# Scaling the bonus into its block matrix, moving one product to GpSimd, and weaving all instruction orders anew

### What is the reference?

```python
xn = _ln(x, ln1_w, ln1_b)
sx = _token_shift(xn, state[:, i1])
xxx = jnp.tanh((xn + sx * maa_x) @ maa_w1).reshape(b, l, 5, 1, 32)
xxx = jnp.matmul(xxx, maa_w2).reshape(b, l, 5, E)
x5 = xn[:, :, None] + sx[:, :, None] * (maa_stack + xxx)
w = jnp.exp(-jnp.exp(time_decay + jnp.tanh(x5[:, :, 1] @ decay_w1) @ decay_w2))
r, k, v = x5[:, :, 3] @ Wr.T, x5[:, :, 0] @ Wk.T, x5[:, :, 2] @ Wv.T   # then split into heads
g = jax.nn.silu(x5[:, :, 4] @ Wg.T)
u = faaaa[None, :, :, None]                     # the "bonus", per head and channel

def step(s, rkvw):
    r_t, k_t, v_t, w_t = rkvw
    a = k_t[:, :, :, None] * v_t[:, :, None, :]
    out = jnp.einsum('bhk,bhkd->bhd', r_t, u * a + s)
    return (a + w_t[:, :, :, None] * s, out)
```

### Which lines change?

The product r*u*k on VectorE becomes r*k on GpSimd, and u goes into the block matrix that TensorE multiplies it by: ScalarE makes two scaled copies of that matrix. A round's multiplication by r on GpSimd follows the new product. All four order strings are new. Among the differences: on VectorE the section z (the token mix that feeds the first low-rank product) now comes ahead of the context's statistics, and the statistics and the normalising both come ahead of the five low-rank outputs; on TensorE the five low-rank outputs are in one block, and one section of keys and values that stood ahead of the product for r comes after it; a section of part k now stands after VectorE's round 0 too. TensorE's sections of part k ahead of the first section of layer 1's attention are 23 as before. The last 13 sections of TensorE are unchanged.

```diff
--- before.py
+++ after.py
@@ -83,17 +83,17 @@
 
 TAKE = {
     "tensor":
-        "aaaaakaakkaaaaaakaarairekkrkkrererrrkkrkkrkerkskskkfkhfkkhfekhkffhfhhkfhkfhbbkkkkkkkbkkkkkkkbkkbkbbb"
-        "kfhkkkkfhfhkkkkkkkkkfkkkhkfhkkkkfkhkkqkklqkkplvqoplvqoqlpqvlpqlvpolvqpovlpovpovookkkkkfkhkkqkklqkkqp"
-        "lvlqoplvqopqlvplqpvolpvqovlpovpovoolfhlllllllllllll",
+        "aaaaakaaaaakkaaaaarkkrekkrarikrerrkkrkkrkrerksksekfehfkkhkfkkhkffhfhhfkhfhkbkkkkbkkkkkkkkkbkkbkbkbbb"
+        "kfkhkkkkkfkhfhkkkkkkkkfkhfhkkkkfkkhkkkkqkkqlqlpqlvqpolvqlpovlpovqpovlpqvolpkvopkvookkkkkkfhkkkqkqlql"
+        "plvqpolvpqolvpqovlpqovlpqvlpovopvoolfhlllllllllllll",
     "scalar":
-        "aaaaaaaakakiaesaekekssskfehkfhewfhexfhwkxbkxwbkbbbxwbwkxfhwxfkhxkfwhwkfhxwqxlqwpxlvwqpxvwkqlxwqlpwqv"
-        "plqvwpxllvpqxvlpxvpwxvwxkwfhxwqwxlqxwpqvwlqkxplvwqlpxqwlvpqlvpwxplvqxvlpvpxwvxxfhwllll",
+        "aaaaaasaaakeiakkiaeessskkfhefhkefhwxhfekxxwbkkwbbbbwbxxwwkxfhkwfhwfxhkxkfhwwxqwxqklqpwlqwvqlpxlvqpxv"
+        "lwplvxqpwvxplqvwxplvwpxvxkwxfhwwqxqlwxqlpvwlqpxkwvpqlxvplqwxvlwpqvpxlqvplwvxpvxxfhwllll",
     "vector":
-        "aaaeaaaaeaakarrrrrrrrrrkrrrrrrrrskasfkhffhhffhfhhkfhkbbbkbkbbbfkhfhfhkfhfkhkfhfhkllpllpvvlplplvplvlp"
-        "kvplvpvvlfhfhlklpllvlppvlplkpvlpvlpvlvpvvlfhfhllll",
+        "aaaaeeaaaaaarrkrrrrrrrrrkrrrrrkrsasfkhffhhffhfhhkfhkbbkbbkbbbkfhfhfkhfhkfhkfhfhkllpllplvplpvlkvlpvpv"
+        "lpvlpvvlfhfhklllplplvpklvplvplvplvpvlpvvlfhfhllll",
     "gpsimd":
-        "akkedaaarrrrerrrrsswewxwxwxxbbwwxxxwwllxwxwxwxwwxwwxxxwxwxllwxwxwwxwxwxwwxxxxwllwx",
+        "akkedaaarrrrrrrrresswexxwwxwxxbbwwxwxwllxwxwxwwwxxwxwxwxxwxllxwwwxxwwxwxwwxxxxllwwx",
 }
 
 
@@ -195,6 +195,7 @@
         inverse = sb("inverse", [P, ROWS])
         idle = sb("idle", [P, T])
         inverse_T = sb("inverse_T", [ROWS, P])
+        blocks_u = sb("blocks_u", [P, C, P])
         gvar = sb("gvar", [P, 2, L])
 
         xn3 = end.take(J, E)
@@ -332,6 +333,7 @@
         var_made = [[sem(f"variance_made_{n}_{j}") for j in range(J)] for n in range(NORMS)]
         rs_made = [[sem(f"inverse_deviation_made_{n}_{j}") for j in range(J)] for n in range(NORMS)]
         folded, fold_read = sem("values_folded"), sem("fold_read")
+        bonus_blocks_made = sem("bonus_blocks_made")
         HALVES = range(C)
         D = range(S)
         DVE_ADDS = (1, 3)
@@ -344,8 +346,8 @@
         GA = Steps(sem("gpsimd_a_steps"), [f"mix {i}" for i in range(MIX) if i not in DVE_ADDS])
         PR = Steps(sem("tensor_r_steps"), [f"spread {d}" for d in D[:Q + 2]] + ["collect 0"] + [f"spread {d}" for d in D[Q + 2:]]
                    + ["bonus", "collect 1"])
-        VR = Steps(sem("vector_r_steps"), ["ruk"] + [n for d in D for n in (f"kv {d}", f"scan {d}")] + ["bonus v"])
-        GR = Steps(sem("gpsimd_r_steps"), [f"read {d}" for d in D])
+        VR = Steps(sem("vector_r_steps"), [n for d in D for n in (f"kv {d}", f"scan {d}")] + ["bonus v"])
+        GR = Steps(sem("gpsimd_r_steps"), ["rk"] + [f"read {d}" for d in D])
         PS = Steps(sem("tensor_s_steps"), ["cen", "var"])
         AS = Steps(sem("scalar_s_steps"), ["row", "sq", "cen", "gn rs"])
         VS = Steps(sem("vector_s_steps"), ["att", "gn blocks"])
@@ -589,8 +591,10 @@
                     spread_values(d)
                 yield "bonus"
                 pe.wait_ge(VR.sem, VR.at(f"kv {S - 1}"))
-                for c in HALVES:
-                    last = mm(chan(R0)[:, c, :], blk, zr[:, c, :])
+                pe.wait_ge(GR.sem, GR.at("rk"))
+                pe.wait_ge(bonus_blocks_made, 1)
+                for c in HALVES:
+                    last = mm(chan(R0)[:, c, :], blocks_u[:, c, :], zr[:, c, :])
                 last.then_inc(PR.sem, PR.one("bonus"))
                 yield "collect 1"
                 collect(1)
@@ -1025,6 +1029,10 @@
                 act.wait_ge(folded, 1)
                 act.copy(wlo, ps[:, B1, 0:P])
                 act.activation(blo[:], ps[:, B1, P:P + 1], ACT.Identity, bias=col[:, BO0:BO0 + 1]).then_inc(fold_read, 1)
+                yield "bonus blocks"
+                for c in HALVES:
+                    last = act.activation(blocks_u[:, c, :], blk, ACT.Copy, scale=vec("faaaa", c))
+                last.then_inc(bonus_blocks_made, 1)
 
             def part_s():
                 yield "row"
@@ -1283,11 +1291,6 @@
                 ve.scalar_tensor_tensor(gT, gT, 1.0, chan(A0), ALU.add, ALU.mult).then_inc(VA.sem, VA.one("gate"))
 
             def part_r():
-                yield "ruk"
-                ve.wait_ge(AA.sem, AA.at("rT"))
-                for c in HALVES:
-                    last = ve.scalar_tensor_tensor(zr[:, c, :], rT[:, c, :], vec("faaaa", c), kT[:, c, :], ALU.mult, ALU.mult)
-                last.then_inc(VR.sem, VR.one("ruk"))
                 for d in D:
                     yield f"kv {d}"
 
@@ -1585,11 +1588,12 @@
                     gp.tensor_tensor(seq2(mix[:, i]), seq2(mix[:, i]), xs[:, :, :, 1:], ALU.add).then_inc(GA.sem, GA.one(f"mix {i}"))
 
             def part_r():
+                yield "rk"
+                gp.wait_ge(AA.sem, AA.at("rT"))
+                gp.nop(nofuse=True)
+                gp.tensor_tensor(zr, rT, kT, ALU.mult).then_inc(GR.sem, GR.one("rk"))
                 for d in D:
                     yield f"read {d}"
-                    if d == 0:
-                        gp.wait_ge(AA.sem, AA.at("rT"))
-                        gp.nop(nofuse=True)
                     gp.wait_ge(VR.sem, VR.at(f"scan {d}"))
                     if d >= Q:
                         gp.wait_ge(PR.sem, PR.at("collect 0"))
```

### Where does the old version spend its time?

The page is one execution under the profiler, slowest core; times in us unless marked ns, Lnnn a source line. Parts: engine busy times, 40 slices in busy tenths (PEclk is TensorE's granted clock), DMA queues, the critical chain, the costliest instruction groups (busy, mean ns, idle before and its releaser), DMA issues.

```text
span 224.5 us, 5548 instructions; the slowest of 8 cores (222.8 to 224.5 us)
## 1 busy us (share of the span) xinstructions
PE 209.4 (93%) x2147; PEld 179.2 (80%) x2147; DVE 133.9 (60%) x301; ACT 122.1 (54%) x276; POOL 99.5 (44%) x94
## 2 busy tenths in 40 slices
PE   7689999999999999989989999999899999997995
PEld 6456788678788898769768899989788888986994
DVE  3529579965786595667535457766356567646400
ACT  2311419026154469359477687775776777662820
POOL 4434225940101724675526664439486353335500
PEclk9999999999999999999999999999999999999999
DMA  5996954043465643556205322166423231244001
GB/s 137 276 298 174 354 150 133 11 96 31 109 134 221 182 122 99 108 149 187 96 0 176 107 96 98 19 162 201 140 96 118 93 118 55 93 134 150 3 0 47
DMA packets 11194, 27.92 MB, mean 124 GB/s; under 512 B 2432, under 2 KB 5392, under 8 KB 10912
## 3 DMA queue, kind: packets, MB, share of 16 engines
q1 hardware_dynamic: 11024, 27.04, 42.3%
q0 software_dynamic: 144, 0.52, 0.7%
HBM read 27.28 MB, written 0.28 MB: 123 GB/s over the span
## 4 chain that ended last, share of the span: by engine, by line
PE 54%; DVE 23%; ACT 7%; issue 6%; DVEq 5%; DMA 3%; POOL 1%; SPq 0%; ACTq 0%; POOLq 0%
PE ps L459 50%; DMA second_area<-in_ctx 3%; DVE first_area L1308 3%; DVE st L1234 2%; ACT v_hi L1085 2%; PE ps L910 2%; DVE c_lo L1537 2%; ACT probs L1071 2%; ACT second_area L1085 1%; DVEq L1303 1%; DVE red L1448 1%; PE ps L469 1%; DVE mv L1236 1%; DVE probs L1400 1%; DVE r L1476 1%
## 5 line engine op out<-in xcount | busy, mean ns | idle before, releaser
L1628 POOL TENSOR_TENSOR w_lo<-raw,w_hi 128x512 fp32r<-128x512 f32 x54 | 70.5, 1320 | 67.1 <-ACT w_hi L1209 66.0
L1209 ACT CAST w_hi<-raw 128x512 fp32r<-128x512 f32 x54 | 32.7, 626 | 4.7 <-PE ps L459 2.8
L1147 ACT COPY kT<-ps 128x512 f32<-128x512 f32 x16 | 9.4, 590 | 27.0 <-PE ps L459 27.0
L459 PE MATMUL ps<-first_area 128*128 128x256 f32 (+5 forms) x108 | 21.7, 373 | 1.4 <-DVE first_area L1247 1.4
L459 PEld LDWEIGHTS ps<-first_area 128*128 128x128 f32 (+4 forms) x108 | 15.6, 184 | 6.5 <-issue 4.0
L1537 DVE SCALAR_TENSOR_TENSOR c_lo<-ps,consts_sb,spread 128x256 fp32r<-128x256 f32 x32 | 14.0, 478 | 9.4 <-ACT spread L1195 9.4
L1548 POOL TENSOR_TENSOR rs<-mv,minus_half 128x1 f32<-128x1 f32 x14 | 8.0, 570 | 22.1 <-DVE mv L1238 17.1
L1175 ACT ACTIVATE second_area<-ps,consts_sb 128x256 f32<-128x256 f32 x32 | 13.5, 474 | 5.5 <-PE ps L459 5.5
L1596 POOL TENSOR_TENSOR first_area<-first_area 128x512 f32<-128x512 f32 x8 | 10.2, 1273 | 11.4 <-DVE first_area L1308 11.3
L1195 ACT ACTIVATE spread<-ps,consts_sb 128x256 fp32r<-128x256 f32 x32 | 13.4, 469 | 3.2 <-PE ps L459 3.2
L459 PE MATMUL ps<-v_hi,w_hi 128*128 128x256 f32 x80 | 14.2, 299 | 0.9 <-ACT v_hi L1085 0.8
(11 more groups left out here) (182 smaller groups left out, 464.2 us busy)
## 6 DMA issues: line engine op xcount, KB each, us to landing
raw<-in_qow SPq DMA_DIRECT2D x16, 512.0 KB, 3.6
raw<-in_kvw SPq DMA_DIRECT2D x9, 512.0 KB, 4.7
kv_ring<-in_kvw SPq DMA_DIRECT2D x7, 512.0 KB, 4.8
vb<-value_biases SPq DMA_DIRECT2D x16, 128.0 KB, 4.9
raw<-in_fc SPq DMA_DIRECT2D x4, 512.0 KB, 3.4
second_area<-in_sq SPq DMA_DIRECT2D x1, 1024.0 KB, 9.0
first_area<-in_sq SPq DMA_DIRECT2D x1, 1024.0 KB, 12.2
consts_sb<-in_consts SPq DMA_DIRECT2D x1, 834.0 KB, 6.4
```

What stands on the lines that cost most here:

```text
L459: return pe.matmul(out, lhsT, rhs, start=start, stop=stop, **kw)
L1147: act.copy(kT3[:, 2 * m:2 * m + 2, :, 0:L].rearrange("p hd b l -> p (hd b) l"), ps[:, KB, :].rearrange("p (n l) -> p n l", l=L)).then_inc( ...
L1209: act.copy(w_hi[half][:, n % SPLIT_RING], raw_half(n, half)).then_inc(s[f"hi_made_{half}"], 1)
L1628: gp.tensor_tensor(w_lo[half][:, n % SPLIT_RING], raw_half(n, half), w_hi[half][:, n % SPLIT_RING].bitcast(F32), ALU.subtract)\
```

### How fast was the old version?

| | before |
|---|---|
| time, median of 3 runs | 226.65 us (226.41 to 226.68) |
| profiled execution, span of the slowest core | 224.5 us |
| spans of the 8 cores | 222.8 to 224.5 us |
| TensorE busy | 209.4 us (93%) |
| VectorE busy | 133.9 us (60%) |
| ScalarE busy | 122.1 us (54%) |
| GpSimd busy | 99.5 us (44%) |
| chain that ended last | TensorE 54%, VectorE 23%, ScalarE 7%, issue 6% |

### What happened to the run time?

The kernel now needs 1.2% less time.

The changed kernel takes 223.21 us (median of 4 runs, 223.10 to 225.76) beside 226.67 us before: the ratio is 0.9879, with a 95% interval of 0.9831 to 0.9927. The ratio goes by the means: one of the four runs took 225.76 us, so the mean is 223.82 us and the gain by it about 2.8 us.

A forecast was written before the change was run, and what follows sets the result against it. TensorE was taken to bound the kernel where the change acts. 226.65 - 0.8 (opening) - 0.2 (idle from 12 to 64 us) = 225.65 us, predicted as 225.7 us, range 224.1 to 227.2 us.

The forecast's parts named there:

- The token mix ahead of the statistics: Opening: the mix can start about 0.8 us earlier, so about 0.8 of TensorE's 1.41 us idle time goes.
- The recurrence starts about 2 us earlier: Recurrence: 0.88 us of VectorE products and one part k section of about a microsecond no longer stand ahead.
- TensorE has no idle time to give up there: 12 to 64 us: TensorE is busy 51.05 of 52.00 us, so the same sections only change places.
- 0.2 was forecast: 12 to 64 us: of the remaining 0.9 us of TensorE idle time, some may go, say 0.2 us.
- a lead paid back by the key products behind it: Recurrence: its earlier start of about 2 us is paid back by key products that then stand behind it.
- New weaving from 88 to 120 us: 88 to 120 us: TensorE is idle 2.7 us between layers; new weaving may give or take half a microsecond.
- The way to the other side, waits in layer 3: After 120 us: layer 3's new orders add TensorE waits, about 227.3 us; slower by over 0.2% had chance 0.17.

### Why the prediction had the direction right and the size wrong

The forecast was 225.7 us, a gain of about 1 us; the gain was 3.46 us between medians. The main cause of the measured time is the new weaving of the orders, not the moved product: with all new orders and the old arithmetic the kernel ran at 0.9893 (0.9865 to 0.9921) of its time before, with the full change at 0.9879 (0.9831 to 0.9927). And within the orders it is layer 2's stretch, which went from 28.06 to 25.61 us, -2.45 us, on every core.

- **The token mix ahead of the statistics, 0.8 us: borne out.** That swap alone made the kernel 0.6 us faster (ratio 0.9973, 0.9960 to 0.9986). In the full change the opening is 0.40 us shorter in the median, within a scatter between cores of over 1 us.
- **The recurrence starts about 2 us earlier: right.** VectorE's round 0 moved from 29.65 to 26.28 us on the profiled core, 3.4 us, of which 1.2 is that core's opening. From TensorE's first low-rank product to round 0 it took 17.55 us on every core before and 15.35 to 15.38 after, 2.2 us less; with the product back on VectorE it took 16.26, so 0.9 us is the product's and 1.3 the orders'.
- **"TensorE has no idle time to give up there": this step failed for the stretch.** It read a busy TensorE (51.05 of 52 us) as one at its pace. TensorE's 348 matrix instructions of layer 0 took 59.59 us before and 58.22 after, 1.37 us less where 0.2 was forecast. The idle gaps between them were 0.84 to 0.91 us and fell to 0.07 to 0.09 on seven of the eight cores (the eighth waited 1.4 us for a load). The other 0.6 us went where the engine counts as busy, and was not followed further. The moved product was worth 0.85 of the 1.37 us there (59.07 us with it put back); at the end of the kernel the two times' intervals allow it that much or nothing, so that it is worth nothing in total, as was argued, is not shown. The reason given, a lead paid back by the key products behind it, is not what happened in layer 0. (Of part k's sections 24, not 23, stand ahead of layer 1's attention, in both orders.)
- **Layer 1, from 64 to 88 us, had no term in the forecast.** It cost 1.09 us (15.83 to 16.92 us on the median core).
- **New weaving from 88 to 120 us "may give or take half a microsecond", put into the sum as nothing: this is the term that was mis-sized.** It gave 2.45 us. The new order in layers 1 and 2 alone made the kernel 1.2 us faster (ratio 0.9948, 0.9925 to 0.9971), with layer 1 at 17.11 us (+1.28) and layer 2 at 25.67 us (-2.39). The profile of before had one reason in plain sight: four scalings of VectorE on the chain took 2.27 us where the four before them took 1.19, because a GpSimd product ran beside them. With two GpSimd sections changed over in the changed kernel, they went from 1.15 back to 2.25 us and layer 2's stretch from 25.61 to 26.69 us. That is 1.08 of the 2.45 us by experiment. A key copy among the exponentials (0.45 us) and a key part ahead of the mixing (0.47 us) are read from the timelines and were not tried alone; the rest, about 0.45 us, is what remains by subtraction, and its cause stays open.
- **The way to the other side, waits in layer 3: it did not come.** Layer 3's stretch went from 85.75 to 85.50 us.

A lead ahead of layer 1 does not reach the end by itself. New orders up to the first section of layer 1 had won 1.2 us by then and ended at 0.9998 (0.9988 to 1.0008), because in layer 1 GpSimd's split now began just ahead of a VectorE subtraction instead of just behind it, and the subtraction took 2.30 us in place of 1.23. New orders up to the end of layer 1 had won as much, paid 1.10 us in layer 1 (16.93 in place of 15.83) and ended at 1.0001 (0.9985 to 1.0016). With layer 1's cost paid once and layer 2's gain taken, the opening's lead reaches the end. Why the new layer 1 costs 1.09 us in the changed kernel is read from ScalarE's queue alone (an exponential behind a copy that waits for keys). That layer 2's new order needs it is shown by the run with layer 2's new order and layer 1's old one: it was slower by 0.9%, with a wait of up to 2.9 us where the two orders met and, on five of eight cores, a granted clock of 0.50 for some microseconds behind it.

The Trainium skill, page "SBUF — State Buffer", section "Who interferes with whom", says that a VectorE instruction in a two-port mode and a GpSimd instruction exclude each other for the whole of the first one, and that two SBUF inputs on VectorE contend with a GpSimd read. The traces agree: the scaling took 1.473 us in place of 0.342, to just past the end of GpSimd's 1.30 us product, and the subtraction with two SBUF inputs took 2.30 us in place of 1.23 when GpSimd began first, and its usual 1.23 us when it began first itself. In which mode the scaling ran the trace does not show.

### What carries over to other kernels?

Where one engine is busy over 90% and orders are woven anew, compare time for equal work between points at which both orders have done the same, over all cores, and not busy shares in equal windows. In the trace of before, look for instructions of one shape whose longest is far over their median (here 1.473 beside 0.342 us): on a chain with GpSimd at work beside it, it was a microsecond that an order alone won, and in another run one that was lost when a lead changed which engine began first. A join of two orders is only as good as the loads and casts that the first left behind for the second.

### What did the runs show of the hardware?

- A GpSimd product of 1.28 to 1.30 us held up a VectorE scaling of 0.34 us (128x256, float32, SBUF to SBUF) until it had ended: the four took 2.18 to 2.27 us together in every core of the kernel before, and 1.14 or 1.15 us with nothing beside them.
- A VectorE subtraction with two SBUF inputs (128x1024) and a GpSimd split: the one that began first kept its time. Begun 0.06 us after the split, the subtraction took 2.30 us in place of 1.23 (and the next split, begun behind it, 2.26 us in place of about 1.3). Begun 0.17 us ahead of it, the subtraction took 1.23 us and the split 2.21.
- With layer 2's new order behind layer 1's old one, after a wait of TensorE of 2.12 to 2.94 us for a copy that stood behind a late load, five of eight cores were granted 0.50 of the clock (1.2 GHz) for some microseconds; three cores with waits of 1.54, 1.70 and 2.71 us kept 1.00 (2.4 GHz).
- The stretches agree between the cores of one run within 0.12 us in layer 2 (28.02 to 28.14, 25.60 to 25.62), so that differences of a few tenths of a microsecond can be read there, when the total time of the slowest core scatters by 0.3 us and more. The opening does not: 10.39 to 12.10 us.
